# Attention over edges: one stage with a running softmax per target in place of a maximum stage and a sum stage

**Trace summary.** The page is one execution under the profiler, slowest core; times in us unless marked ns, Lnnn a source line. Parts: engine busy times, 40 slices in busy tenths (PEclk is TensorE's granted clock), DMA queues, the critical chain, the costliest instruction groups (busy, mean ns, idle before and its releaser), DMA issues. The chain is left out here.

```text
span 6466.8 us, 123966 instructions
## 1 busy us (share of the span) xinstructions
PE 5101.9 (79%) x27989; PEld 3926.1 (61%) x28012; DVE 4234.2 (65%) x14730; ACT 2848.6 (44%) x6258; POOL 4361.7 (67%) x4641
## 2 busy tenths in 40 slices
PE   8889966679997886999655434338999989998776
PEld 6556656646666885767422134337888867776665
DVE  3566658854544786888677621216888878776788
ACT  5333347744443554444200000006777764443666
POOL 8688856658886877766277678875666657887222
PEclk9899989979998998999888766668999999999999
DMA  8566667736665663555311244443333325554665
GB/s 323 124 121 122 124 161 223 221 103 127 130 129 158 206 206 122 162 163 159 130 34 32 61 97 76 74 56 99 107 108 109 109 88 92 85 87 66 225 224 186
DMA packets 584565, 845.56 MB, mean 131 GB/s; under 512 B 216827, under 2 KB 334035, under 8 KB 579859
## 3 DMA queue, kind: packets, MB, share of 16 engines
q1 hardware_dynamic: 405587, 691.27, 33.5%
q0 software_dynamic: 178752, 151.88, 16.7%
HBM read 465.84 MB, written 375.78 MB: 130 GB/s over the span
## 5 line engine op out<-in xcount | busy, mean ns | idle before, releaser
L1143 POOL DMA_INDIRECT xg<-x,gidx x588 | 608.2, 1034 | 244.4 <-issue 181.1
L330 POOL DMA_INDIRECT agg<-summed,cidx x392 | 630.4, 1608 | 196.0 <-issue 111.5
L2020 PE MATMUL pc_a<-msg_a,same_a 128*128 128x168 f32 x980 | 258.1, 450 | 403.3 <-ACT summed_a L2007 346.4
L2020 PEld LDWEIGHTS pc_a<-msg_a,same_a 128*128 128x128 f32 x980 | 245.0, 305 | 416.9 <-issue 290.2
L403 DVE TENSOR_TENSOR pr<-pf,ws 128x512 f32<-128x512 f32 x196 | 135.6, 692 | 512.7 <-PE pf L490 395.6
L1154 POOL DMA_INDIRECT agg<-summed,cidx x196 | 317.5, 1620 | 78.2 <-issue 57.3
L1966 POOL DMA_INDIRECT agg<-summed_a,cidx_a x196 | 311.5, 1589 | 69.6 <-issue 58.5
L1317 ACT ACTIVATE ob<-po 128x416 f32<-128x416 f32 (+1 forms) x392 | 197.7, 504 | 354.0 <-PE po L1394 185.0
L1886 PE MATMUL pm_m<-arow_m,ones_m 128*128 128x512 bf16 x392 | 151.5, 477 | 227.6 <-DVE top_m L1833 225.3
L519 PEld LDWEIGHTS pc<-ob,same 128*128 128x128 f32 x1960 | 279.5, 194 | 83.4 <-issue 83.4
L2202 POOL TENSOR_TENSOR rs_n<-ve_n,wsb 128x4 f32<-128x4 f32 x98 | 98.7, 1007 | 338.0 <-DVE nm_n L2190 338.0
(11 more groups left out here) (354 smaller groups left out, 17650.5 us busy)
## 6 DMA issues: line engine op xcount, KB each, us to landing
ar_n<-agg SPq DMA_DIRECT2D x194, 322.0 KB
agg<-zero SPq DMA_DIRECT2D x50, 768.0 KB
ar_n<-agg SPq DMA_DIRECT2D x97, 384.0 KB
agg<-zero SPq DMA_DIRECT2D x50, 672.0 KB
ar_n<-agg SPq DMA_DIRECT2D x97, 336.0 KB
agg<-zero_h SPq DMA_DIRECT2D x25, 1288.0 KB, 5.4
agg<-zero SPq DMA_DIRECT2D x50, 644.0 KB
x<-xn_n SPq DMA_DIRECT2D x97, 324.0 KB, 3.5
```

What stands on the lines that cost most here:

```text
L330: pool.indirect_dma_start(agg, bass.IndirectOffsetOnAxis(ap=cidx[r][:, t:t + 1], axis=0), summed[u][:, t, :], None, compute_op=ALU.add).th ...
L1143: pool.indirect_dma_start(xg[s][r][:, t, 0:XR], None, x, bass.IndirectOffsetOnAxis(ap=gidx[s][r][:, t:t + 1], axis=0)).then_inc(gathered[r ...
L2020: last = pe.matmul(pc[:, t, 0:W], same[u][:, s, t * P:(t + 1) * P], msg[u][:, s, :], start=(s == t), stop=(s == T - 1))
```

**Starting point.**

| what | value |
|---|---|
| profiled execution, its own time | 6468.58 us |
| its span | 6466.8 us |
| busy share: TensorE, VectorE, GpSimd, ScalarE | 79%, 65%, 67%, 44% |
| the two attention stages, with start and end | from about 3150 to about 4375 us |
| row maxima of the maximum stage (L1833) | 196 of 1221 ns |
| indirect adds of the sum stage (L1966) | 196 of 1589 ns |
| indirect reads of the maxima tables (L1777) | about 960 ns each |
| exponent of the sum stage (L2002) | 0.22 us |
| equality matmuls of the sum stage (L2020) | 980 of 450 ns, 258.1 us busy |

**Computes.**

```python
a = jnp.einsum('ehk,hk->eh', _smooth_leaky(alpha), alpha_dot)
amax = jax.lax.stop_gradient(jax.ops.segment_max(a, edge_dst, num_segments=n))
a = jnp.exp(a - amax[edge_dst])
a = a / (jax.ops.segment_sum(a, edge_dst, num_segments=n)[edge_dst] + 1e-12)
ns = jax.ops.segment_sum(vs * a[..., None], edge_dst, num_segments=n).reshape(n, H * H0)
nv = jax.ops.segment_sum(vv * a[..., None, None], edge_dst, num_segments=n).reshape(n, H * H1, 3)
```

**Patch.** Both attention stages become `attention_phase`. Each batch finds the maximum of every target within itself, makes its weighted sums relative to that maximum, reads the target's running sums and running maximum (rows of 176) from `agg`, rescales both parts to the larger maximum, and writes the rows back. Matmuls `across` carry the maxima between the four tiles of a batch. Equality masks are made on ScalarE. Values are stored head by head so that sum and weight of a head are neighbours. Layer 0's edge stage also makes and stores `first`, which marks the first edge of each target in its tile.

```diff
+            def fetch(i, r, k, parts):
+                pool.wait_ge(cidx_in[r], 16 * (k + 1))
+                pool.wait_ge(sent, 16 * T * i)
+                for t in range(T):
+                    pool.indirect_dma_start(old[r][:, t, 0:W], None, table, bass.IndirectOffsetOnAxis(ap=cidx[r][:, t:t + 1], axis=0)).then_inc(old_in[t // 2], 16)
+            def send(i, r, k, parts):
+                for t in range(T):
+                    pool.wait_ge(new_ok, 2 * i + t // 2 + 1)
+                    pool.indirect_dma_start(table, bass.IndirectOffsetOnAxis(ap=cidx[r][:, t:t + 1], axis=0), new[r % 2][:, t, :], None).then_inc(sent, 16)
+            long_pipeline(pool, ((9, fetch), (9, send)))
...
+            def rise(g):
+                    v.wait_ge(old_in[g], 32 * (i + 1))
+                    v.tensor_tensor(new[u][:, q, S:W], old[r][:, q, S:W], old[r][:, q, W:W + H], ALU.max).then_inc(nm_ok, 1)
+                    v.tensor_tensor(gap[:, q], old[r][:, q, S:W + H].rearrange("p t (j h) -> p t j h", j=2),
+                                    new[u][:, q, S:W].unsqueeze(2).to_broadcast([P, 2, 2, H]), ALU.subtract).then_inc(gap_ok, 1)
+            def join(g):
+                    v.wait_ge(share_ok, n + 1)
+                    v.wait_ge(sum_ok, i + 1)
+                    v.tensor_tensor(by_head(kept[:, q]), by_head(old[r][:, q, 0:S]), share[:, q, 0].unsqueeze(3).to_broadcast([P, 2, H, K + 1]), ALU.mult).then_inc(part_ok, 1)
+                    v.tensor_tensor(by_head(part[:, q]), by_head(sums[u][:, q]), share[:, q, 1].unsqueeze(3).to_broadcast([P, 2, H, K + 1]), ALU.mult).then_inc(part_ok, 1)
+                    v.tensor_tensor(new[u][:, q, 0:S], kept[:, q], part[:, q], ALU.add).then_inc(new_ok, 1)
+            long_pipeline(v, ((6, biggest), (7, weighted), (4, largest(0)), (9, rise(0)), (4, largest(1)), (9, join(0)),
+                              (9, rise(1)), (4, largest(2)), (9, join(1)), (4, largest(3)), (4, once), (1, split)))
...
+                for t in range(T):
+                    a.activation(far[u][:, t, :], trow[r][:], ACT.Square, bias=ntf[:, t:t + 1], scale=1.0).then_inc(far_ok, 1)
...
+                a.activation(same[r][:], far[r % 2][:], ACT.Relu, bias=one[:, 0:1], scale=-1.0).then_inc(same_ok, 1)
...
+                    a.activation(share[:, q], gap[:, q], ACT.Exp, scale=0.8).then_inc(share_ok, 1)
+            long_pipeline(a, ((8, summed), (2, copied), (6, weights), (9, shares(0)), (9, shares(1)), (4, equal), (3, masks)))
...
+                for t in range(T):
+                    for s in range(T):
+                        last = pe.matmul(pg[:, t, s, 0:H + 1], same[r][:, s, t * P:(t + 1) * P], lone[u][:, s, :], start=True, stop=True)
...
+            long_pipeline(pe, ((2, turn_rows), (4, spread(0)), (4, spread(1)), (4, spread(2)), (7, add_up), (4, spread(3)), (5, across)))
... edge_phase_01, VectorE's targets, layer 0 alone:
+                for t in range(T):
+                    m = t * P
+                    v.scalar_tensor_tensor(near[:, t, :], trow[r][:, m:m + P], tf[:, t:t + 1], wt("before")[:, t * B + m:t * B + m + P],
+                                           ALU.is_equal, ALU.mult, accum_out=ahead[:, t:t + 1]).then_inc(ahead_ok, 1)
...
+                v.tensor_scalar(first[r][:], ahead[:], 0.0, None, ALU.is_equal).then_inc(first_ok, 1)
```

More of the change, by code:

```diff
@@ L42 @@
 YP = 9
-AW = {0: 161, 1: 161, 2: 168, 3: 192}
+AW = {0: 161, 1: 161, 2: 176, 3: 192}
+VW = 168
 EPS = 1e-5
@@ L218, in edge_phase_01 @@
             away = sb("away", [P, T])
+            ahead = sb("ahead", [P, T])
+            near = sb("near", [P, T, P])
+            first = [sb(f"first{r}", [P, T]) for r in range(R)]
         pt = ps("pt", [P, 2, B])
@@ L246, in edge_phase_01 @@
         idx_out = [sem(f"idx_out{r}") for r in range(R)]
+        ahead_ok = sem("ahead_ok")
+        first_ok = sem("first_ok")
         c_ps = sem("c_ps")
@@ L1043, in edge_phase_23 @@
             sm = sb("sm", [P, T, 64])
-            val = [sb(f"val{u}", [P, T, W]) for u in range(2)]
+            val = [sb(f"val{u}", [P, T, VW]) for u in range(2)]
             zero = sb("zero", [P, ZS * AW[3]])
@@ L1276, in messages @@
                     v.wait_ge(kept[u], 16 * (2 * k + r // 2))
-                    v.tensor_tensor(val[u][:, :, 64:160], vec, m2[:], ALU.add).then_inc(val_ok, 1)
+                    v.tensor_tensor(val[u][:, :, 0:160].rearrange("p t (h k) -> p t h k", h=8)[:, :, :, 8:20], vec.rearrange("p t (h k) -> p t h k", h=8),
+                                    m2[:].rearrange("p t (h k) -> p t h k", h=8), ALU.add).then_inc(val_ok, 1)
                     v.tensor_tensor(sm[:], sm[:], wt("adot").unsqueeze(1).to_broadcast([P, T, 64]), ALU.mult).then_inc(val_ok, 1)
@@ L1664, in _, with attention_phase @@
             pool.wait_ge(len_ok, NP)
-def attention_max_phase(nc, dram, mx, wt):
+def attention_phase(nc, dram, table, wt):
     H = 8
-    HOME = (0, 1, 2, 1)
-    FREE = (4, 2, 4, 2)
+    K = 20
+    S = H * (K + 1)
+    W = AW[2]
     with ExitStack() as ctx:
-        sb = lambda n, s, d=F32: ctx.enter_context(nc.sbuf_tensor(f"{n}_m", s, d))
-        ps = lambda n, s: ctx.enter_context(nc.psum_tensor(f"{n}_m", s, F32))
-        sem = semaphores(nc, ctx, lambda n: f"{n}_m")
+        sb = lambda n, s, d=F32: ctx.enter_context(nc.sbuf_tensor(f"{n}_a", s, d))
+        ps = lambda n, s: ctx.enter_context(nc.psum_tensor(f"{n}_a", s, F32))
+        sem = semaphores(nc, ctx, lambda n: f"{n}_a")
         each = lambda count, f, n, *a: [f(f"{n}{q}", *a) for q in range(count)]
         tidx = each(R, sb, "tidx", [P, T], I32)
-        gidx = each(R, sb, "gidx", [P, T], I32)
         trow = each(R, sb, "trow", [P, B], I32)
         att = each(R, sb, "att", [P, T, H])
+        val = each(R, sb, "val", [P, T, VW])
+        first = each(R, sb, "first", [P, T])
+        cidx = each(R, sb, "cidx", [P, T], U32)
         three = each(2, sb, "three", [P, T, 3, H])
@@ L1686, in attention_max_phase @@
         ones = sb("ones", [P, P], BF16)
+        one = sb("one", [P, 1])
         arow = each(2, sb, "arow", [P, H, B], BF16)
         diag = sb("diag", [P, 4, P], BF16)
[L1689 to L1694, removed]
+        ntf = sb("ntf", [P, T])
+        far = each(2, sb, "far", [P, T, B], BF16)
+        same = each(R, sb, "same", [P, T, B])
+        top = each(2, sb, "top", [P, T, H + 1])
+        lone = each(2, sb, "lone", [P, T, H + 1])
+        miss = sb("miss", [P, T, T])
+        cand = sb("cand", [P, T, T, H])
+        dif = each(2, sb, "dif", [P, T, H])
+        msg = each(2, sb, "msg", [P, T, S])
+        sums = each(2, sb, "sums", [P, T, S])
+        old = each(R, sb, "old", [P, T, W + H])
+        new = each(2, sb, "new", [P, T, W])
+        gap = sb("gap", [P, T, 2, H])
+        share = sb("share", [P, T, 2, H])
+        kept = sb("kept", [P, T, S])
+        part = sb("part", [P, T, S])
         pa = ps("pa", [3 * H, B])
-        pm = each(3, ps, "pm", [P, H, P])
-        l_set = sem("l_set")
+        pm = each(2, ps, "pm", [P, H, P])
+        pg = ps("pg", [P, T, T, 16])
+        pc = ps("pc", [P, T, 256])
         blank = sem("blank")
-        l_out = sem("l_out")
         diag_ok = sem("diag_ok")
@@ L1702, in attention_max_phase @@
         late = each(R, sem, "late")
+        first_in = each(R, sem, "first_in")
+        cidx_in = each(R, sem, "cidx_in")
+        split_ok = sem("split_ok")
         turned = sem("turned")
-        split_ok = sem("split_ok")
         attT_ok = sem("attT_ok")
         row_in = each(2, sem, "row_in")
-        tf_ok = sem("tf_ok")
-        ap_ok = sem("ap_ok")
+        ntf_ok = sem("ntf_ok")
+        far_ok = sem("far_ok")
+        same_ok = sem("same_ok")
         m_ps = sem("m_ps")
         top_ok = sem("top_ok")
-        old_in = each(T, sem, "old_in")
+        lone_ok = sem("lone_ok")
+        g_ps = sem("g_ps")
+        big_ok = sem("big_ok")
+        dif_ok = sem("dif_ok")
+        ex_ok = sem("ex_ok")
+        msg_ok = sem("msg_ok")
+        c_ps = sem("c_ps")
+        sum_ok = sem("sum_ok")
+        old_in = each(2, sem, "old_in")
+        nm_ok = sem("nm_ok")
+        gap_ok = sem("gap_ok")
+        share_ok = sem("share_ok")
+        part_ok = sem("part_ok")
         new_ok = sem("new_ok")
[L1713 to L1716, removed]
+        sent = sem("sent")
         turn = sem("turn")
@@ L1721, in fence, with by_head, long_pipeline @@
             eng.sem_inc(turn, 1)
+        def by_head(a):
+            return a.rearrange("p t (h k) -> p t h k", h=H)
+        def long_pipeline(eng, stages):
+            pipeline(eng, NB, 4 * R, stages)
         block = ctx.enter_context(nc.Block())
-        flat = [mx[t].rearrange("(p r) c -> p (r c)", p=P) for t in range(T)]
         @block.sync
         def _(sp):
-            sp.wait_ge(l_set, 1)
-            for t in range(T):
-                sp.dma_start(flat[t], part[0][:]).then_inc(l_out, 16)
             def load(i, r, k, parts):
-                sp.wait_ge(ap_ok, due(T * (i - 3)))
```

(117 more changed lines are left out.)

170 lines of the change are left out of this document (33 added, 137 removed).

**Predicted.** Write-to-read recurrence was taken to bound attention: 49 batches of 16.5 us plus 105 us make 913 us, not 1225 us, 312 us less. Less 45 us for layer 0 and 15 us for tables: net 252 us, 6220 us (6090 to 6350).

**After the run.** New time over old: 0.9348, so faster.

The change makes the kernel faster: 6043.81 us median (6039.83 to 6063.62, four runs) against 6469.67 us (6466.33 to 6472.73, four runs). The ratio is 0.9348 with a 95% interval of 0.9327 to 0.9369, so about 426 us less. The profiled execution took 6039.83 us beside a span of 6038.1 us.

What follows compares the result with a forecast made beforehand.

Steps and rivals of the forecast that it cites:

- the new ring: New attention stage: one recurrence, write landing, two reads, VectorE's series, last two writes; 15.5 us, taken as 16.5 us a batch.
- The step on the old stages: Both old attention stages: next batch waits for the last write to land; 10.3 and 12.7 us a batch.
- The size of a batch: New attention stage: 15.5 us summed, 16.5 us taken with semaphores and wider rows; 49 batches are 808 us.
- the landing of writes: New attention stage: wait after a batch's last write before the next reads, 2.0 us.
- the two reads: New attention stage: issuing two reads on GpSimd, 2.7 us with the 0.3 us between issues.
- VectorE's series of rises, maxima and joins: New attention stage, in series: two rises 0.5 us each, two maxima 1.2 us each, two joins about 1.5 us each.
- the last two writes: New attention stage: the last two plain writes of a batch take 2.6 us.
- Filling, start and end: New attention stage: filling nine lags and start and end add about 105 us to 808 us.
- TensorE and VectorE hide behind the ring: New attention stage: some 13 us of TensorE and 11.5 us of VectorE work a batch hide if the clock recovers.
- The way to a slower kernel: New attention stage: low TensorE clock and late wide reads, batch over 22 us; 23 us gives about 6540 us; slower 0.08.
- Layer 0's new work: Layer 0's edge stage: four masked sums with accumulator reads, 1.7 us a batch, rows for TensorE later; charged 45 us.
- The wider tables: Tables with wider rows: cost 15 us.

**Why the prediction was wrong: right on the new ring, wrong on the old stages, too small in size.**

The forecast was 6220 us, between 6090 and 6350, and 90% for faster; the time is 6044 us. The direction was right and so was what sets the new stage. What set the old stages was not, though that didn't change the number; the number failed on terms that were charged too high and on one that nobody had.

- **The main cause: a batch has half as many indirect transfers, and they were what filled the old stages.** Before, GpSimd issued eight indirect transfers a batch in each of two attention stages without a pause, 10.3 us a batch in one and 12.7 us in the other, 23.0 us together. After, it issues eight in all. They take 10.2 us with their gaps (0.98 us on average and 0.30 us each), and a ring (read the running rows, rescale, write, wait for landing) stretches the batch to 15.2 us. The stages fell from 1214.7 to 826.6 us, 388 of the 426 us.
- **The step on the old stages was wrong.** The forecast said that a recurrence through the tables set them, the next batch waiting for the last write to land. The trace of before shows GpSimd waiting 1.5 us for that in 400 us of the maximum stage and not at all in 500 us of the sum stage; its gaps are the 0.30 us between two instructions. The forecast took the length of an old batch from counted instructions, so the wrong reason cost it nothing. That GpSimd's issuing set the old stages is read from their trace; no run changed the transfers there.
- **The new ring was named rightly**, and two runs show it from both sides. With the reads taken from a table that isn't written, a step ahead and without their wait for the writes, a batch took 13.5 us and the kernel 5928 us; with four more reads put into the ring a batch took 20.2 us, all of the added 5.0 us, and the kernel 6300 us.
- **The size of a batch was padded.** The forecast summed 15.5 us from the rows and then took 16.5 us "with semaphores and the wider rows". It is 15.2 us: 49 times 1.3 us are 64 us. That the bare sum came so near is partly luck, since its errors cancel. Too short were the landing of writes (2.0 us, measured 2.2) and of reads (1.8 us, measured 2.1), and the 0.8 us from a join to the write that waits for it weren't in the sum. Too long were the two reads (2.7 us, measured 2.3), VectorE's series of rises, maxima and joins (6.4 us, measured 5.7) and the last two writes (2.6 us, measured 2.25).
- **Filling, start and end** were put at 105 us; 826.6 less 49 times 15.2 us leaves 82 us, 23 us less. Both old stages together were 1215, not 1225 us, which takes 10 us off again: 13 us more gained.
- **TensorE and VectorE hide behind the ring**, as forecast. TensorE was busy for 12.7 us and VectorE for 11.0 us of a batch. With 12 of the 16 new matmuls across tiles left out, TensorE fell from 84% to 64% busy and the kernel took 6054 us, no less than with them. The way to a slower kernel, TensorE at a low clock and late reads, didn't come: the granted clock did stay at 0.78 to 0.79, between the levels of 1.2 and 2.4 GHz, but that was enough.
- **Layer 0's new work was charged 45 us and cost 1.8 us** in the two profiled executions of before and after; with that work alone put into the kernel before it cost about 10 us, an estimate from the medians, and never near 45 us. The forecast saw that VectorE waits 4.2 us a batch there and still charged half of the work as if it delayed TensorE. VectorE's wait before its products there fell from 114.7 to 87.5 us in 400 us, so most of the work was taken up by it. The wider tables were charged 15 us; the stages that clear and read them changed by under 1 us.
- **42 us came from a stage that the change doesn't touch**, and no term stood for it. In the node stage of layer 1 VectorE had stood still nine times for 4.5 us on average, for no engine or transfer, while 45 more packets were fetched on the instruction queue (56 against 11). The stalls are gone after the change. Layer 0's additions alone, in the kernel before, took that stage from 487.4 to 448.6 us and the kernel from 6468 to 6439 us; 85 idle instructions ahead of the stage removed the stalls too, and the kernel took 6448 us. What did it is code ahead of VectorE's loop, not the new algorithm, and the packets point to the place of the loop's own code. The Trainium skill (Runtime: NRT & Kernel Launch, "Instruction fetch mechanics") says that a taken branch whose target lies outside the two pages held forces a fetch before execution goes on. The trace agrees in that the packets come with the stalls; no run here shows which addresses the loop has.

Taken together: 64 us for the batch, 13 us for filling and the old stages, 43 us for layer 0, 15 us for the tables and 42 us for the code's place are 177 us. The forecast was 252 us less, and the two profiled executions, to which the terms belong, differ by 429 us.

**What to carry to other kernels.**

First ask what fills a batch. In the old stages it was one engine's own issuing: add up its instructions with the gaps between them, because there GpSimd's busy share of 75 and 81%, with 0.30 us between two instructions, was a full engine. Fewer transfers are then the gain to look for. Only where the engine has real waits, as in the new stage, and a batch must see its predecessor's writes to a table, count the ring: issue of reads, landing, the arithmetic that can't run ahead, issue of writes, landing. Sum the ring from rows and don't pad it twice. Before crediting a change with a gain, compare every stage, also those that it doesn't touch, and look for idle time put down to "issue" once for each pass of a loop: a shift of code ahead of it can take it away, and might bring it.

**What the runs showed of the hardware that was not expected.**

- In the attention stages an indirect transfer of 128 rows kept GpSimd for 0.95 to 0.99 us (median by line; 1.57 us for an add), and 0.30 us passed before its next instruction, so eight a batch filled both old stages. Four more reads in the new stage cost 5.0 us a batch, 1.25 us each.
- A loop can pay about 4.5 us in each pass for its own instructions, 41 us in a stage of 487 us, and lose that by unrelated instructions ahead of it.
- With those stalls gone, the stage took 445 to 449 us in the five kernels with layer 0's additions and 464 us in the one with 85 memsets, where more of VectorE's small operations ran beside GpSimd's multiplications and took 1.2 us rather than 0.16 us. That this collision makes up the 18 us was read from the trace, not tried.
- In the new stage TensorE's pairs of 512-column matmuls take 1.06 us after the 9-column matmuls across tiles and a wait of 1.8 us, and 0.59 us later in the same batch (timeline of the kernel after):

```profile
3507.26 4.17 PE L2014 MATMUL pg_a<-lone_a,same_a 128*128 128x9 f32 x32
...
3513.20 1.01 PE L1987 MATMUL pa_a<-wsb,three_a 128*24 128x128 f32 x4 [1.77 <-DVE three_a L1861]
...
3514.01 1.06 PE L2000 MATMUL pm_a<-arow_a,ones_a 128*128 128x512 bf16 x2
...
3517.33 0.59 PE L2000 MATMUL pm_a<-arow_a,ones_a 128*128 128x512 bf16 x2
```

Without the ring TensorE was 97% busy and its granted clock was 0.78 all the same; with 12 of the 16 narrow matmuls of a batch left out it was 0.74, at 64% busy. What holds it there stays open.
